# Moving the application of the feed-forward's normalisation from DVE to ACT

## The edit

DVE no longer writes fz. From mean and root it makes a 128x4 tile of shifts, fnm = -mean * root, and ACT then writes fz as Identity(h * root + fnm), one instruction for each of the four token tiles. ACT does this at the start of each step that has a feed-forward half, ahead of x_conv. PE's order and POOL's are as they were.

```diff
--- before.py
+++ after.py
@@ -182,6 +182,7 @@
         dmax, dmaxp, wpart = S(92, 3), S(96, 3), S(100, 4)
         bmax = S(104, 1)
         cm2, sm2 = S(108), S(112)
+        fnm = S(116)
 
         def pcol(name, n=0, w=1):
             return par[:, PCOLS[name][0] + n:PCOLS[name][0] + n + w]
@@ -224,6 +225,7 @@
         f_st, f_mv, f_ve, f_rs, f_z, f_zT, f_zh, f_zl, f_f1, f_g, f_f2, f_y, f_yT, f_h = (sem("ffn_" + n) for n in (
             "stats", "meanvar", "vareps", "rstd", "z", "zT", "zh", "zl", "f1", "g", "f2", "y", "yT", "h"))
         l_nm = sem("last_shift")
+        f_nm = sem("ffn_shift")
         l_st, l_mv, l_ve, l_rs, l_z, l_zT, l_zh, l_zl = (sem("last_" + n) for n in (
             "stats", "meanvar", "vareps", "rstd", "z", "zT", "zh", "zl"))
         e_wo, e_h2, e_st, e_mv, e_ve, e_rs, e_z, e_zh, e_zl, e_T, e_mm, e_out = (sem("end_" + n) for n in (
@@ -624,6 +626,17 @@
                         after(act, c_yT, u)
                         nc.scalar.activation(cx, TC[:, :], ACT.Silu, bias=pcol("ln1_b", L), scale=pcol("ln1_w", L)).then_inc(c_x, 1)
 
+                    def z_ffn():
+
+                        act.wait_ge(f_nm, uf + 1)
+                        after(act, f_zT, uf)
+                        for t in range(TPS):
+                            last = nc.scalar.activation(fz[:, P * t:P * t + P], h[(k - 1) % 2][:, t, :], ACT.Identity,
+                                                        bias=fnm[:, t:t + 1], scale=rs["f"][:, t:t + 1])
+                        last.then_inc(f_z, 1)
+
+                    if r.ffn(k):
+                        z_ffn()
                     if r.n == 1 and k >= 2:
                         act.wait_ge(e_out, 2 * (tau - 2) + 1)
                         nc.scalar.dma_start(out[bass.ds((tau - 2) * P, P), 0:HV], h2[k % 2][:, 0:HV]).then_inc(s_out[k % 2], 16)
@@ -1212,8 +1225,9 @@
 
                     def z_ffn():
                         dve.wait_ge(f_rs, uf + 1)
-                        after(dve, f_zT, uf)
-                        normalise("f", fz, lambda t: hf[:, t, :]).then_inc(f_z, 1)
+                        after(dve, f_z, uf)
+                        V.scalar_tensor_tensor(out=fnm, in0=mv["f"][:, :, 0], scalar=-1.0, in1=rs["f"][:, :],
+                                               op0=ALU.mult, op1=ALU.mult).then_inc(f_nm, 1)
 
                     def low_halves(f, l):
                         if f and ffn:
```

## What the kernel has to compute

```python
def body(h, p):                       # DEPTH = 4 layers, DIM = 128, DFF = 512
    y = silu(layernorm(h, l1w, l1b))
    y = sconv(y, pr + 1j * pi, lr + 1j * li)
    h = h + y * scl
    y = layernorm(h, l2w, l2b)        # the normalisation that the change moves
    y = silu(einsum('blf<-bld,fd', y, w1) + b1_)
    y = einsum('bld<-blf,df', y, w2) + b2_
    return (h + y, None)
...
h = tok(x)                            # 16 x 512 tokens: four gathered rows of a table summed, 1024 wide
h = h + attn(layernorm(h))            # in-projection 1024->128, 4 layers of body, layernorm, out-projection 128->1024
h = h + dense(layernorm(h))           # 1024->1024, its weight with low-rank updates added
```

## The kernel as it stood

| | us |
|---|---|
| median of 3 runs | 1767.44 |
| lowest, highest | 1764.19, 1767.62 |
| the profiled execution, its own time | 1768.32 |
| its span in the trace | 1766.1 |
| busy: PE, DVE, POOL, ACT | 1550.6 (88%), 1342.6 (76%), 918.8 (52%), 528.6 (30%) |

### One profiled run, no edit

How to read it: one execution, slowest core, us unless ns; L and a number is a source line. 1 busy time by engine, 2 the same in 40 slices (tenths; PEclk the granted TensorE clock), 3 DMA queues, 4 the chain that set the end, 5 groups by cost and what they waited for, 6 DMA issues and landing times.

```text
span 1766.1 us, 21484 instructions
## 1 busy us (share of the span) xinstructions
PE 1550.6 (88%) x7059; PEld 805.8 (46%) x7059; DVE 1342.6 (76%) x3224; ACT 528.6 (30%) x723; POOL 918.8 (52%) x957
## 2 busy tenths in 40 slices
PE   3478867779986899989998999899989998999999
PEld 2344434344443445444544454445544554455444
DVE  7637486858875888888887888788978897877553
ACT  3222323333322333333332333333333332223200
POOL 5724554247773666556664666466656664322100
PEclk8699988899998999999999999999999999999999
DMA  9977996347964567747683777377747773000011
GB/s 225 228 254 217 297 228 129 94 116 146 214 133 99 99 133 141 152 88 141 135 158 69 148 136 158 68 153 143 151 80 136 144 148 72 24 25 25 30 42 48
DMA packets 82421, 230.76 MB, mean 131 GB/s; under 512 B 8572, under 2 KB 19076, under 8 KB 81416
## 3 DMA queue, kind: packets, MB, share of 16 engines
q0 software_dynamic: 39168, 146.82, 46.8%
q1 hardware_dynamic: 41416, 79.45, 12.4%
q10 hardware_dynamic: 1728, 3.15, 0.5%
HBM read 191.63 MB, written 54.55 MB: 139 GB/s over the span
## 4 chain that ended last, share of the span: by engine, by line
DVE 28%; PE 22%; DMA 20%; POOL 15%; issue 10%; ACT 4%; SPq 0%; POOLq 0%; DVEq 0%; ACTq 0%
DMA G<-comb_hi,idx_hi 5%; DVE conv L1325 5%; DMA out<-AR 5%; POOL G L426 4%; PE TF L916 4%; DVE st_e L1157 3%; DVE AR L1299 3%; PE FW L722 3%; POOL rs_c L476 3%; DMA G<-tok_wt,idx_sb 2%; POOL rs_f L476 2%; DMA G<-tok_w 2%; DVE ezT L1312 2%; DMA G<-ptab,idx_sb 2%; DMA G<-comb_lo,idx_sb 2%
## 5 line engine op out<-in xcount | busy, mean ns | idle before, releaser
L899 PE MATMUL FO<-we,ezT 128*128 128x512 f16 x1024 | 394.3, 385 | 0.0
L898 PE MATMUL FO<-we,ezT 128*128 128x512 f16 x1024 | 394.2, 385 | 0.0
L900 PE MATMUL FO<-we,ezT 128*128 128x512 f16 x1024 | 394.2, 385 | 0.0
L916 PE MATMUL TF<-fg,w 128*128 128x512 f32 x512 | 241.9, 595 | 0.0
L625 ACT ACTIVATE conv<-TC,par 128x512 f32<-128x512 f32 x64 | 49.8, 778 | 466.0 <-PE TC L722 466.0
L426 POOL DMA_INDIRECT G<-comb_lo,idx_sb x80 | 138.9, 1736 | 89.9 <-ACT G L554 37.2
L426 POOL DMA_INDIRECT G<-comb_hi,idx_hi x96 | 158.2, 1648 | 48.2 <-issue 26.0
L1325 DVE TENSOR_TENSOR_SCAN conv<-sm,conv 128x512 f32<-128x512 f32 x128 | 175.2, 1409 | 10.4 <-POOL conv L530 10.1
L426 POOL DMA_INDIRECT G<-tok_wt,idx_sb x80 | 132.1, 1651 | 75.0 <-DMA G<-tok_wt,idx_sb 42.4
L679 ACT ACTIVATE fg<-F1a,b1p,sm 128x512 f32<-128x512 f32 x128 | 99.5, 777 | 229.0 <-PE F1a L821 228.6
L1312 DVE SCALAR_TENSOR_TENSOR ezT<-FW,ezT 128x1024 f16<-128x1024 f32 x64 | 78.3, 1224 | 111.0 <-ACT ezT L684 110.7
(11 more groups left out here) (234 smaller groups left out, 2931.6 us busy)
## 6 DMA issues: line engine op xcount, KB each, us to landing
out<-AR SPq DMA_DIRECT2D x58, 256.0 KB, 4.2
out<-oh SPq DMA_DIRECT2D x58, 256.0 KB, 3.1
we<-tok_w SPq DMA_DIRECT2D x8, 1024.0 KB, 16.9
G<-tok_w SPq DMA_DIRECT2D x8, 1024.0 KB, 12.8
comb_hi<-tok_wt SPq DMA_DIRECT2D x6, 1024.0 KB
comb_lo<-tok_wt SPq DMA_DIRECT2D x6, 1024.0 KB
we<-ffn_wt SPq DMA_DIRECT2D x4, 1024.0 KB, 8.4
comb_hi<-tok_wt SPq DMA_DIRECT2D x2, 1028.0 KB
```

The source lines that it names most:

```text
L898: mm(FO[:, o], zh, we[:, v, 0, o], start=v == 0, stop=False)
L899: mm(FO[:, o], zh, we[:, v, 1, o], start=False, stop=False)
L900: last = mm(FO[:, o], zl, we[:, v, 0, o], start=False, stop=v == VC - 1)
L916: return mm(TF[:, :], w2[:, Lf, c, :], fg[:, c, :], start=c == 0, stop=c == FC - 1)
```

## A guess before measuring

PE was taken to set the pace in the middle steps: +0.6 - 0.67 us each, -2 to 0 us over 40 steps, plus 0 to +5 us in steps 0 and 1, giving 1768 us, no change, range 1755 to 1781 us.

## Measured

New time over old: 1.0199, so slower.

The changed kernel takes 1799.44 us (median of 4 runs, 1798.28 to 1803.59) against 1766.82 us for the kernel before (median of 4 runs): 32.6 us slower, a ratio of 1.0199 with a 95% interval of 1.0177 to 1.0221. That is above the range that was predicted (1755 to 1781 us).

What follows compares the result with a forecast made beforehand.

Steps and rivals of the forecast that it cites:

- the later fz and the shorter queue of DVE cancel there: Middle steps: PE loses 0.6 us at fz and wins back 0.67 at the dense input, -2 to 0 us over 40 steps.
- steps 0 and 1 of a round add 0 to 5 us: PE already waits for fz there; later fz costs up to 0.6 us each, partly hidden, partly repaid by DVE's gain.
- its 40 middle steps: The steps in which PE was taken to set the pace, each changed by +0.6 - 0.67 us, practically nothing.
- the 1.63 us of the last normalisation: ACT's time for four such instructions in the last normalisation, taken as the time ACT would need for fz.
- 0.6 was forecast: Middle step: fz ready at 855.35 instead of 854.72 us, so PE stands about 0.6 us more before transposing fz.
- the gap that was to pay for it: PE's 0.67 us idle before transposing the dense layer's input, late through DVE's queue; the change was to remove it.
- DVE's 1.1 us a step: DVE time freed in each step: 1.26 us of fz work removed, 0.16 us added for the shift.
- 0.8 were forecast: The part of DVE's 1.1 us that was to reach the dense layer's input, in us.
- as forecast (0.3): ACT reaches the convolution's silu some 0.3 us later, a delay that POOL and the scans pass on.
- The way to slower that was named: Dense input set by the convolution's chain behind ACT; 0.6 us stay in some 40 steps, 1791 us; slower by over 0.2%: 0.33.

## Review

### Why the prediction was wrong

The prediction held that PE's pace in the middle steps decides, that the later fz and the shorter queue of DVE cancel there, and that steps 0 and 1 of a round add 0 to 5 us: 1768 us, no change. Measured were 1799.4 us.

- **The main cause is a step that the prediction left out: what else stands in ACT's queue behind the new instructions.** In round 1, and there alone, ACT issues stores of the output, and in steps 2 to 7 that of the finished half tile AR was the first thing it did in a step. The change put the four fz instructions ahead of it, and these wait for the shift that DVE makes some 6 us later. In the step that was looked at the store went out 6.5 us after ACT had begun to write the feed-forward's result (fy) of the step ahead, instead of 1.1. DVE then stood up to 8.2 us for it to land before it could overwrite AR (40.1 us in five steps); fzl, the low half of the transposed fz, stands behind AR in DVE's order, and PE waited 23.4 us for it in the same five steps, at a granted clock of 0.92 instead of 1.00 over them. These steps took 27 to 34 us instead of 21 to 27. The prediction had them among its 40 middle steps, at a change of practically nothing. With the store put back to its place alone, the changed kernel took 1786.7 us instead of 1799.4; with the late store alone, and nothing else of the change, the old kernel took 1784.3 us instead of 1766.9. So the late store costs 17 us by itself, and taking it out of the changed kernel gives back 12.7 us by the medians, 14.5 by the traces and 19 by the ratios: the largest single part, 12.7 to 19 of the 32.6. The trace of the old kernel showed how little room there was: the store was issued at 483.97 us, and DVE overwrote its source from 491.45 on.
- **The same omission cost a second part in round 0.** There ACT is held in blocks of the setup's table product until late in the step, so the fz that DVE had written at 91.7 us came from ACT at 112.9. Some 14 us were lost by the end of round 0, and with DVE writing fz in that round they came back there. But round 1 took up a part of them, and the whole kernel ended 0.8 us earlier by its median, 5 by its ratio and 7.4 by its trace, with intervals that overlap; with the store put back as well, DVE writing fz in round 0 gave 5.3 us by the medians (1786.7 to 1781.5). The size is known no better than that.
- **In the middle steps the price was right and the gain that was to pay for it mis-sized.** ACT's four instructions took 1.65 us, as the 1.63 us of the last normalisation let expect, and PE lost 0.59 us at fz where 0.6 was forecast. But the gap that was to pay for it, 0.67 us, is the idle time of the weight loads, which run ahead of the matmuls. The matmuls themselves had lost only 0.33 us there, and 0.06 in the transposes behind. So a middle step is 20.95 instead of 20.76 us, not level, and 24 of them cost 5 us. This is read from one step of each trace and from the length of the 24; no run tested it by itself. The Trainium skill says in PSUM — Partial Sum Buffer, section Engine vs sequencer instructions, that TensorE's queue lets a weight load overlap matmuls in flight while matmuls keep their order; the two idle times of one pair, 0.67 and 0.17 us in the old trace, agree.
- **Nothing of DVE's 1.1 us a step reached the dense layer's input, where 0.8 were forecast.** ACT's silu of the convolution was 0.25 us later, as forecast (0.3). But POOL's root for the dense layer, before the change begun ahead of DVE's scans and done in 0.19 + 0.56 us, now ran beside them and took 1.10 + 1.48 us, the two scans took 2.86 instead of 2.45, and DVE waited 0.40 us for the root. The input was complete 7.76 us after the start of the convolution's transposes, 7.70 before. The gap closed only because PE itself came later. Why both took longer side by side was not tested.
- **Step 1 of a round costs more than the later fz.** There PE stands without work until fz comes. Of the 22 waits for fz (22.8 us) before the change, 13 with some 18 us lay in steps 0 and 1, the others elsewhere; in the steps 1 of rounds 1 to 6 they grew from 15.5 to 22.1 us with the change. With ACT writing it (and the store and round 0 put right) PE stood 3.64 instead of 2.93 us in one such step, and the granted clock was 0.57 instead of 0.79 over the 8 us in which the transposes of fz begin: it was at the lower of its two levels, 1.2 GHz, for six single microseconds instead of three. The five such steps took some 1.8 us more each, two and a half times the delay of fz itself: 9 us where the prediction allowed 0 to 5 for steps 0 and 1 together. In the changed kernel itself the same five steps cost 5.6 us, and the six steps 0 behind the start of round 2 became 2.5 us shorter. When DVE wrote fz in these steps, and in round 0, and the store kept its place, the kernel took 1777.6 us.
- **The way to slower that was named, 24 us from a delay never repaid in the middle steps (1791 us), was not what happened.** Two thirds of the delay were repaid (0.39 of 0.59 us in the step looked at). Of the 9 us that stayed when DVE wrote fz in round 0 and in steps 1 and the store kept its place, 5 are in the middle steps and some 4 spread over other steps; those 4 were not traced to a cause.

The cost of ACT's instructions was no surprise either. The Trainium skill, in ScalarE: Activation LUTs, section What ACT_TABLE_LOAD costs, gives an activation 186 ns and 0.833 ns for each column, 93 ns more for each scale or bias read from a tile, and an overlap of 93 ns between neighbours. An estimate by it for four of 128 columns with both operands is 4 x 479 - 3 x 93 = 1637 ns, and the trace agrees: 483 ns for one and 1.65 us for four.

### What to carry to other kernels

Work that moves to another engine brings its wait with it, and everything behind it in that engine's queue now waits too: list what stands behind the new place in each round and each branch, stores above all, and see whose buffer hangs on them. An engine that is 30% busy isn't free at the moment it is needed. Size a gap of TensorE by the matmul rows, not by the weight loads, and compare the start of the matmul with that of the one before.

### What the runs showed of the hardware

- A store issued from ACT's queue left only when ACT had got past the wait of the instruction ahead of it: 529.91 us, 0.01 us after the start of the first fz instruction. It waited for that wait and not for the four instructions to be done: the other three began at 530.30. The Trainium skill, PSUM — Partial Sum Buffer, section Engine vs sequencer instructions, calls the queues of ACT, DVE and POOL strictly first in, first out; the trace agrees in that the store didn't pass the wait ahead of it.
- A store of 256 KB took 8.75 us from its issue on ACT's queue (529.91) to the end of DVE's wait (538.66), and 9.53 us in the same step with the store back at its place (499.35 to 508.88, with a wait of 3.48 us); before the change it had landed in less than 7.48 us. So a buffer that is overwritten 7.5 us after the issue was near its limit already.
- A stand of PE that was 0.7 us longer (3.64 instead of 2.93 us) was followed by transposes of 1.12 instead of 0.66 us, and the granted clock was 0.57 instead of 0.79 over 8 us. Five such steps took 1.8 us more each on average (143.7 instead of 134.8 us).
- 32 to 34 us added in five steps of round 1 left 13 to 17 at the start of round 2, as the steps after them took part of it up: three steps fell from 96.0 us to 75.9 and 79.6. PE's waits for other engines in these three summed to 24 us before the change and to 11 after it.
